# Routing scores of a conditioned expert layer: from split operands on the whole TensorE array to plain f32 on its four quarters

## The chip, the cores and the metric

The kernel runs on one core of a Trainium2 chip. The metric is the device time of one execution in microseconds. TensorE does the matrix products, VectorE and ScalarE the elementwise work, GpSimd and SyncE issue transfers. The names PE, DVE, ACT, POOL and SP in the profile are TensorE, VectorE, ScalarE, GpSimd and SyncE. PSUM is the memory that TensorE writes, eight banks of 512 f32 columns on 128 partitions; SBUF is the memory from which it reads.

## What is computed

The input x has 128 items of 64 channels by 1024 positions, all f32. Each item has a condition index that picks one of 16 matrices of 64 by 64. The result of that product goes, as 8192 rows of length 1024, through a layer of 64 experts of rank 16: the rows are scored, the best 16 experts chosen, their softmax weights multiply the up-projected row, which is then projected down; x is added.

```
y      = einsum('bct,bcd->bdt', x, weights[cond])      # conditioning
xf     = y.reshape(8192, 1024)
scores = xf @ Wr.T                                     # routing, 8192 x 64
gates  = softmax of the 16 largest scores of a row, 0 elsewhere
h      = einsum('nd,krd->nkr', xf, A)                  # up, 64*16 = 1024 wide
out    = x + 2.0 * einsum('nkr,kdr->nd', h * gates, B) # down
```

## The kernel before

The 8192 rows are 16 groups of 512, taken in pairs: eight rounds, called r or q in the code. A group's conditioned y stands in SBUF transposed, as blocks of 128 of the 1024 positions by 512 rows. b11 and b12 hold the first and second half of group 0, b21 and b22 those of group 1.

A round conditions y in eight steps (BATCH: which group and which pair of position blocks a step has). `condition` makes a step's two blocks with 32 f32 products of 64x64 by 64 columns, each on one quarter of the TensorE array: the quarter is set by the partitions from which an operand is read (upper or lower half) and to which the result is written. The results go to banks 0 and 1 of bank_bc. ScalarE copies them to b11 and so on (`batch`, first part), then rounds the copy to f32r into the high half of a slot (`batch`, second part), and VectorE puts the remainder into the low half (`batch_lo`). The slots serve the up-products; for group 1, whose plain blocks no up-product reads from the split, the split goes to tmp_hl and only routing reads it.

`route` scores a step. The router's weights wr_t hold, for each position block, the high part of the 64 experts' weights in columns 0 to 63 and the low part in 64 to 127. Four matmuls over the whole array, 128x128 by 512 columns f32r, add the step to bank 2 (group 0) or bank 3 (group 1) of bank_bc: rows 0 to 63 of the bank get the high part's product, rows 64 to 127 the low part's. After four steps `scores_out` copies the bank to sg0, `scores_by_rows` transposes it with four matmuls, and `rows_of` adds the two halves into rows2, from which VectorE picks the experts (`gating`).

The up-projection of a pair is done in seven products by Strassen's scheme in Winograd's form. Product j has four rows m, each twelve matmuls of 128x128 by 512 f32r columns (`up_product`). Products 0, 2, 4 and 6 write bank_a, 1, 3 and 5 write bank_bc, so the odd ones share their banks with conditioning and routing. VectorE forms the sums of blocks (`up_combine`: S1 = b21 + b22, S3 = b11 - b21 into b21, S2 = S1 - b11 into b11, S4 = b12 - S2 into b12; each in two halves), ScalarE and VectorE split them (`up_hi`, `up_lo`). Since S3, S2 and S4 overwrite b21, b11 and b12, they come after the last read of those blocks.

The order on each engine is written out by hand. On TensorE, steps 1 to 4 of round r+1 stand behind the rows of product 6 of round r, steps 5 to 7 behind rows 0 to 2 of product 0, and step 0 behind product 5. The transposes of a tile of B (`turn_b`, by halves through banks 2 and 3) and of the gates (`turn_gates`, bank 3) stand there too. Round 0 has another order, since A's tiles are transposed ahead of it. All engines meet through counters: y_ps (step conditioned), y_kept (copied out), y_hid and y_lod (split), y_used (routed), s_out (scores in sg0), st_ps (transposed), rows_out (in rows2), bt_out and gt_out (B tile and gates copied out).

When all rounds are done, the down-projection runs over 32 pairs of row tiles with seven products each (`product`, line 1236), on other buffers.

## Time and profile before

| | us |
|---|---|
| three runs | 1416.39, 1419.44, 1421.74 |
| median | 1419.44 |
| the profiled execution | 1416.44 |
| its span, first to last instruction | 1414.8 |
| TensorE busy in the span | 1395.1 |
| VectorE, ScalarE, GpSimd busy | 896.1, 496.0, 76.6 |

Durations come from the one profiled execution. "Busy" of TensorE counts time in which at least one matmul is in flight; matmuls overlap, so the duration of one (0.39 us for 512 columns) is longer than the distance between two (0.23 us). What a matmul costs in a row of others is read from the chain of waits, which gives time by distance. The ends of matmuls are modelled by the profiler, the starts are recorded. Products of plain f32 show as two records each.

### The profile page before, as it was taken

Reading aid. Unit: us, or ns where it says so; the run is one execution under the profiler, and the core shown is the slowest. Engines: PE = TensorE matmul, PEld = TensorE weight load, DVE = VectorE, ACT = ScalarE, POOL = GpSimd, SP = SyncE. Lnnn points to the kernel's source line nnn. Section 1 sums busy time; section 2 is a strip of 40 time slices with the busy share of each in tenths; the row PEclk is TensorE's granted clock in tenths of the full one; section 3 lists DMA queues with packets and bytes.
Section 4 is the critical chain, followed back from the end, with each engine's and each line's share of the span. In section 5 each row is a group of like instructions: output and inputs, shape, how many; then the busy total and the mean of one; then the engine's idle time right before and its main releaser. Section 6 shows DMA issues by size and latency. Waiting matters only on the chain.

```text
span 1414.8 us, 25014 instructions
## 1 busy us (share of the span) xinstructions
PE 1395.1 (99%) x9960; PEld 1143.0 (81%) x9960; DVE 896.1 (63%) x1468; ACT 496.0 (35%) x705; POOL 76.6 (5%) x134
## 2 busy tenths in 40 slices
PE   7999999999999999999999999999999999999999
PEld 6788888888888888888888778888888888888887
DVE  4792762844835627528449786677776667777664
ACT  5545435344354254353345421222222122222211
POOL 1210101002002011020000000000000000000000
PEclk9999999999999999999999999999999999999999
DMA  7225235133342153341437866666666666666561
GB/s 251 79 75 174 93 107 179 48 127 114 121 160 75 64 177 108 111 159 46 142 120 246 308 211 224 225 221 229 226 221 210 214 226 221 229 226 223 209 213 60
DMA packets 157682, 235.99 MB, mean 167 GB/s; under 512 B 9982, under 2 KB 120446, under 8 KB 156030
## 3 DMA queue, kind: packets, MB, share of 16 engines
q1 hardware_dynamic: 153118, 231.31, 47.3%
q0 software_dynamic: 3840, 1.97, 0.5%
q8 instruction: 79, 1.29, 0.4%
q10 hardware_dynamic: 608, 1.11, 0.3%
q14 instruction: 37, 0.30, 0.1%
HBM read 156.76 MB, written 77.59 MB: 166 GB/s over the span
## 4 chain that ended last, share of the span: by engine, by line
PE 95%; DVE 3%; issue 1%; SPq 1%; ACT 0%; DMA 0%; DVEq 0%; ACTq 0%
PE bank_a L1197 24%; PE chain_a L1236 24%; PE bank_bc L1197 18%; PE chain_c L1236 12%; PE chain_b L1236 6%; PE bank_bc L1135 5%; PE bank_bc L1149 3%; PE bank_bc L1150 2%; PE bank_bc L1111 1%; DMA w_f<-in_L_ffn_A 0%; PE bank_bc L1157 0%; DVE b L839 0%; DVE w L819 0%; DVE p L908 0%; DVE op L934 0%
## 5 line engine op out<-in xcount | busy, mean ns | idle before, releaser
L1197 PE MATMUL bank_a<-slot,w 128*128 128x512 f32 x1536 | 366.8, 392 | 1.7 <-DVE slot L844 1.5
L1236 PE MATMUL chain_a<-w,op 128*128 128x512 f32 x1536 | 364.5, 389 | 2.4 <-DVE io L945 1.5
L1236 PEld LDWEIGHTS chain_a<-w,op 128*128 128x128 f32 x1536 | 288.0, 188 | 63.4 <-DVE io L945 2.4
L1197 PEld LDWEIGHTS bank_a<-slot,w 128*128 128x128 f32 x1536 | 285.9, 188 | 64.8 <-DVE slot L844 5.1
L1197 PE MATMUL bank_bc<-slot,w 128*128 128x512 f32 x1152 | 270.3, 391 | 1.9 <-DVE rows L788 1.3
L1197 PEld LDWEIGHTS bank_bc<-slot,w 128*128 128x128 f32 x1152 | 215.0, 188 | 47.1 <-DVE rows L788 1.7
L1236 PE MATMUL chain_c<-w,op 128*128 128x512 f32 x768 | 184.5, 389 | 0.0
L1236 PEld LDWEIGHTS chain_c<-w,op 128*128 128x128 f32 x768 | 144.2, 188 | 29.9
L945 DVE TENSOR_TENSOR io<-chain_a,io 128x512 f32<-128x512 f32 x128 | 88.2, 689 | 119.1 <-PE chain_a L1236 118.9
L680 ACT ACTIVATE op<-p 128x512 fp32r<-128x512 f32 x96 | 57.1, 626 | 300.0 <-DVE p L908 237.4
L680 ACT ACTIVATE op<-s 128x512 fp32r<-128x512 f32 x128 | 80.5, 632 | 147.4 <-PE chain_a L1236 70.9
L776 DVE TENSOR_TENSOR tmp_hl<-b,tmp_hl 128x1024 fp32r<-128x1024 f32 x32 | 39.2, 1226 | 117.0 <-ACT tmp_hl L603 117.0
L591 ACT ACTIVATE b<-bank_bc 128x512 f32<-128x512 f32 x128 | 69.6, 596 | 95.1 <-PE bank_bc L1135 95.1
L638 ACT ACTIVATE slot<-b 128x1024 fp32r<-128x1024 f32 x64 | 65.0, 1054 | 106.6 <-PE bank_a L1197 55.8
L776 DVE TENSOR_TENSOR slot<-b,slot 128x1024 fp32r<-128x1024 f32 x32 | 39.2, 1224 | 95.8 <-ACT slot L603 95.8
L844 DVE TENSOR_TENSOR slot<-b,slot 128x1024 fp32r<-128x1024 f32 x64 | 77.1, 1235 | 27.3 <-ACT slot L638 27.3
L1236 PE MATMUL chain_b<-w,op 128*128 128x512 f32 x384 | 92.2, 389 | 0.0
L934 DVE TENSOR_TENSOR op<-s,op 128x512 fp32r<-128x512 f32 x128 | 87.2, 681 | 0.2 <-ACT op L680 0.2
L1236 PEld LDWEIGHTS chain_b<-w,op 128*128 128x128 f32 x384 | 72.1, 188 | 14.9
L285 POOL DMA_DIRECT2D w_pair<-in_L_cond_weights x120 | 62.2, 518 | 399.9 <-PE bank_bc L1135 382.3
L1135 PEld LDWEIGHTS bank_bc<-w_pair,x_in 64*64 64x64 f32 x4096 | 65.6, 135 | 22.3 <-issue 22.3
L945 DVE TENSOR_TENSOR io<-chain_c,io 128x512 f32<-128x512 f32 x64 | 44.2, 691 | 53.6 <-PE chain_c L1236 53.6
(78 smaller groups left out, 1110.7 us busy)
## 6 DMA issues: line engine op xcount, KB each, us to landing
x_in<-in_x SPq DMA_DIRECT2D x64, 512.0 KB, 4.1
p<-h_dram SPq DMA_DIRECT2D x32, 1024.0 KB, 7.8
gt<-g_dram SPq DMA_DIRECT2D x256, 128.0 KB
io<-in_x SPq DMA_DIRECT2D x32, 1024.0 KB, 5.3
out<-io SPq DMA_DIRECT2D x31, 1024.0 KB, 3.9
h_dram<-out_t SPq DMA_DIRECT2D x96, 256.0 KB, 2.1
h_dram<-out_u SPq DMA_DIRECT2D x8, 1024.0 KB, 5.0
b_stage<-in_L_ffn_B SPq DMA_DIRECT2D x8, 512.0 KB, 4.1
```

Of the source, the lines that this page charges most:

```text
L285: eng.dma_start(w_pair[h * C:(h + 1) * C, gi, t, :], w_cond[bass.ds(w, 1), :, :].rearrange("o c d -> (o c) d")).then_inc(w_landed if r + g ...
L591: last = nc.scalar.activation(by_item(block_[:, i, :]), conditioned(i), ACT.Copy)
L638: nc.scalar.activation(slot(p, half)[:, 0, :, :], halves(Y_BLOCK[j], half), ACT.Copy).then_inc(op_hid, 1)
L680: nc.scalar.activation(op[n % SLOTS][:, 0, :, :], p_block(q, j), ACT.Copy).then_inc(d_hid, 1)
L776: nc.vector.tensor_tensor(to[:, 1, :, :], batch_block(r, k), to[:, 0, :, :].bitcast(F32), ALU.subtract).then_inc(y_lod, 1)
L844: nc.vector.tensor_tensor(slot(p, half)[:, 1, :, :], halves(Y_BLOCK[p % PROD], half), slot(p, half)[:, 0, :, :].bitcast(F32), ALU.subtract ...
L934: nc.vector.tensor_tensor(op[n % SLOTS][:, 1, :, :], p_block(q, j), op[n % SLOTS][:, 0, :, :].bitcast(F32), ALU.subtract).then_inc(d_lod, 1)
L945: nc.vector.tensor_tensor(io[q % IOS][:, tile, ds], chain_of(q, j), io[q % IOS][:, tile, ds], ALU.add).then_inc(o_done, 1)
L1135: last = nc.tensor.matmul(bank_bc[fs, h, (c * TILES + t) * C:(c * TILES + t + 1) * C], x_in[rs, k % 2, t, c * P + f * C:c * P + (f + 1) * ...
L1149: nc.tensor.matmul(bank_bc[:, 2 + gi, :], wr_t[:, c, :], hl[:, 0, i, :], start=(c == 0), stop=False)
L1197: last = nc.tensor.matmul(up_bank(j, m), w7[j][:, a, c, m * P:(m + 1) * P], o[:, b, c % 2, :], start=(first and c == 0 and i == 0), stop=( ...
L1236: last = nc.tensor.matmul(chain_of(q, j), o[:, a, kt, :], w[:, b, kt, :], start=(first and kt == 0 and i == 0), stop=(kt == HK - 1 and i = ...
```

## The change

Routing is done with the plain f32 blocks. wr_t is now f32 and holds the 64 experts' weights once. A step has two position blocks i and two halves h of their 128 positions; `route` makes one product for each of the four combinations, on four quarters: 64 positions by 64 experts, 512 columns. Half h goes to bank 2 + h, block i to partitions 64i to 64i + 63. So a group's scores are spread over two banks, and both groups use the same two, one after the other. `keep_scores` (ScalarE) copies bank 2 to sg0 and `add_scores` (VectorE) adds bank 3 to it. The transposes of the scores go to bank 1 (group 0) and bank 3 (group 1).

The splits of group 1's blocks go away, with tmp_hl; `batch` becomes `keep` and `batch_hi`, and group 0's four splits are the only ones. All eight rounds have the steps in the order of the groups. On TensorE a routing step stands right behind a conditioning step, two steps or more behind its own; the second half of the B tile goes through bank 2 too, and `turn_gates` moves from behind row 0 of product 6 to the end of product 5.

```diff
-        BATCH = [[(0, 0), (0, 1), (1, 0), (0, 2), (1, 1), (0, 3), (1, 2), (1, 3)]]
-        BATCH += [[(0, 0), (0, 1), (1, 0), (1, 1), (0, 2), (0, 3), (1, 2), (1, 3)]] * (UPAIRS - 1)
+        BATCH = [(gi, pair) for gi in range(2) for pair in range(4)]
...
-            def batch(r, k):
+            def keep(r, k):
...
-                gi, pair = BATCH[r][k]
-                if gi == 0:
-                    if r > 0 and pair in (0, 2):
-                        act.wait_ge(m_ps, HK * (PROD * r + pair // 2 - 1))
-                elif pair == 0:
-                    if r > 0:
-                        act.wait_ge(hu_stored, 16 * r)
-                else:
-                    act.wait_ge(y_used, STEPS8 * r + BATCH[r].index((1, pair - 1)) + 1)
-                act.wait_ge(y_kept, n + 1)
-                nc.scalar.activation(batch_split(r, k)[:, 0, :, :], block_, ACT.Copy).then_inc(y_hid, 1)
...
+            def batch_hi(r, k):
+                act.wait_ge(y_kept, STEPS8 * r + k + 1)
+                if r > 0 and k in (0, 2):
+                    act.wait_ge(m_ps, HK * (PROD * r + k // 2 - 1))
+                nc.scalar.activation(batch_split(r, k)[:, 0, :, :], batch_block(k), ACT.Copy).then_inc(y_hid, 1)
+
+            def keep_scores(r, gi):
+
+                act.wait_ge(y_used, STEPS8 * r + 4 * gi + 4)
                 if gi == 1:
                     act.wait_ge(st_ps, 2 * r + 1)
                 elif r > 0:
                     act.wait_ge(gt_stored, 32 * r)
-                nc.scalar.activation(sg0[:, :], bank_bc[:, 2 + gi, :], ACT.Copy).then_inc(s_out, 1)
+                nc.scalar.activation(sg0[:, :], bank_bc[:, 2, :], ACT.Copy).then_inc(s_kept, 1)
...
+            def add_scores(r, gi):
+
+                dve.wait_ge(y_used, STEPS8 * r + 4 * gi + 4)
+                dve.wait_ge(s_kept, 2 * r + gi + 1)
+                nc.vector.tensor_tensor(sg0[:, :], bank_bc[:, 3, :], sg0[:, :], ALU.add).then_inc(s_out, 1)
...
                     if j == 0:
-                        batch_lo(q, 5)
                         if q == 0:
                             weights_lo(0, 1)
-                        batch_lo(q, 6)
-                        batch_lo(q, 7)
-                        rows_of(q, 0)
-                        if q == 0:
-                            weights_lo(0, 2)
-                    if j == 1:
+                        else:
+                            batch_lo(q, 2)
+                            batch_lo(q, 3)
+                        add_scores(q, 0)
                         up_combine(q, S1, 0)
                         up_combine(q, S3, 0)
                         up_combine(q, S2, 0)
+                    if j == 1:
+                        rows_of(q, 0)
+                        add_scores(q, 1)
+                        if q == 0:
+                            weights_lo(0, 2)
                         up_combine(q, S1, 1)
+                        up_combine(q, S3, 1)
                         rows_of(q, 1)
                         up_lo(p + 1, 0)
-                        up_combine(q, S3, 1)
                         up_combine(q, S2, 1)
...
-                        pe.wait_ge(gt_out, n)
+                        pe.wait_ge(bt_out, 2 * n + 1)
...
             def route(r, k):
-                gi, pair = BATCH[r][k]
-                pe.wait_ge(y_lod, STEPS8 * r + k + 1)
-                if pair == 0 and r > 0:
-
-                    pe.wait_ge(bt_out, 2 * r + 1 + gi)
-                hl = batch_split(r, k)
-                for i in range(2):
-                    c = 2 * pair + i
-                    nc.tensor.matmul(bank_bc[:, 2 + gi, :], wr_t[:, c, :], hl[:, 0, i, :], start=(c == 0), stop=False)
-                    last = nc.tensor.matmul(bank_bc[:, 2 + gi, :], wr_t[:, c, :], hl[:, 1, i, :], start=False,
-                                            stop=(c == DC - 1))
+
+
+
+                gi, pair = BATCH[k]
+                pe.wait_ge(y_kept, STEPS8 * r + k + 1)
+                if pair == 0:
+                    if gi == 1:
+                        pe.wait_ge(s_out, 2 * r + 1)
+                    elif r > 0:
+
+                        pe.wait_ge(bt_out, 2 * r + 2)
+                        pe.wait_ge(gt_out, r)
+                for h, i in ((0, 0), (1, 1), (0, 1), (1, 0)):
+                    rs = slice(h * C, (h + 1) * C)
+                    last = nc.tensor.matmul(bank_bc[i * K:(i + 1) * K, 2 + h, :], wr_t[rs, 2 * pair + i, :],
+                                            batch_block(k)[rs, i, :], start=(pair == 0), stop=(pair == 3))
                 last.then_inc(y_used, 1)
...
                                 condition(0, 3)
+                                route(0, 0)
                             elif m == 1:
                                 condition(0, 4)
+                                route(0, 1)
                                 route(0, 2)
-                                route(0, 3)
                                 condition(0, 5)
                             elif m == 2:
-                                route(0, 4)
+                                route(0, 3)
                                 condition(0, 6)
                             else:
-                                route(0, 5)
                                 condition(0, 7)
-                                route(0, 6)
+                                for k in (4, 5, 6, 7):
+                                    route(0, k)
                                 scores_by_rows(0, 0)
-                        elif j == 0 and m < 3:
-                            condition(q, 5 + m)
-                            route(q, 4 + m)
                         elif j == 0:
-                            scores_by_rows(q, 0)
+                            if m < 3:
+                                condition(q, 5 + m)
+                                route(q, 3 + m)
+                            else:
+                                route(q, 6)
+                                route(q, 7)
+                                scores_by_rows(q, 0)
                         if j == 1 and m == 0:
-                            route(q, 7)
-                        if j == 1 and m == 1:
                             scores_by_rows(q, 1)
                         if more and j == 5 and m == 3:
                             condition(q + 1, 0)
                             turn_b(q + 1, 0)
+                            turn_gates(q)
                         if more and j == 6:
                             condition(q + 1, 1 + m)
-                            route(q + 1, m)
+                            if m == 0:
+                                turn_b(q + 1, 1)
+                            else:
+                                route(q + 1, m - 1)
```

What stands in a row on TensorE around the end of product 0 in round 1, in the kernel before. w7_0 and w7_1 are the weights of products 0 and 1, ident the identity of a transpose.

```order
L1197 MATMUL bank_a<-slot2,w7_0 128x512 [waits t_out]
L1197 MATMUL bank_a<-slot2,w7_0 128x512 x5
L1197 MATMUL bank_a<-slot3,w7_0 128x512 x6
L1157 MATMUL bank_bc<-ident,sg0 128x128 [waits s_out]
L1157 MATMUL bank_bc<-ident,sg0 128x128 x3
L1197 MATMUL bank_bc<-slot0,w7_1 128x512 [waits y_lod,y_kept]
L1197 MATMUL bank_bc<-slot0,w7_1 128x512 x5
L1197 MATMUL bank_bc<-slot1,w7_1 128x512 [waits y_lod]
L1197 MATMUL bank_bc<-slot1,w7_1 128x512 x5
L1149 MATMUL bank_bc<-tmp_hl,wr_t 128x512 [waits y_lod]
```

The same place in the changed kernel, from the step before the last row of product 0 on.

```order
L1134 MATMUL bank_bc<-w_pair,x_in 64x64 x31
L1154 MATMUL bank_bc<-b21,wr_t 64x512 [waits y_kept]
L1154 MATMUL bank_bc<-b21,wr_t 64x512 x3
L1206 MATMUL bank_a<-slot2,w7_0 128x512 [waits t_out]
L1206 MATMUL bank_a<-slot2,w7_0 128x512 x5
L1206 MATMUL bank_a<-slot3,w7_0 128x512 x6
L1154 MATMUL bank_bc<-b22,wr_t 64x512 [waits y_kept]
L1154 MATMUL bank_bc<-b22,wr_t 64x512 x3
L1154 MATMUL bank_bc<-b22,wr_t 64x512 [waits y_kept]
L1154 MATMUL bank_bc<-b22,wr_t 64x512 x3
L1164 MATMUL bank_bc<-ident,sg0 128x128 [waits y_kept,s_out]
L1164 MATMUL bank_bc<-ident,sg0 128x128 x3
```

Routing steps 6 and 7 have come ahead of product 1 and stand together, with up-product matmuls ahead of them and transposes behind.

The same stretch of the program on VectorE in the kernel before, from the last splits on.

```order
L776 TENSOR_TENSOR tmp_hl<-b22,tmp_hl 128x1024 [waits y_hid] x2
L786 COPY rows2<-bank_bc 128x256 [waits bt_stored,st_ps]
L788 TENSOR_TENSOR rows2<-bank_bc,rows2 128x256
L839 TENSOR_TENSOR s1<-b21,b22 128x1024 [waits s_made,bt_ps,y_kept]
L839 TENSOR_TENSOR b21<-b11,b21 128x1024 [waits y_lod,s_made]
L839 TENSOR_TENSOR b11<-s1,b11 128x1024 [waits y_lod,s_made]
L839 TENSOR_TENSOR s1<-b21,b22 128x1024 [waits s_made,y_kept]
L786 COPY rows2<-bank_bc 128x256 [waits st_ps]
L788 TENSOR_TENSOR rows2<-bank_bc,rows2 128x256
L844 TENSOR_TENSOR slot2<-b11,slot2 128x1024 [waits op_hid]
```

And in the changed kernel.

```order
L775 TENSOR_TENSOR sg0<-bank_bc,sg0 128x512 [waits s_kept,y_used]
L840 TENSOR_TENSOR s1<-b21,b22 128x1024 [waits s_made,bt_ps,y_kept]
L840 TENSOR_TENSOR b21<-b11,b21 128x1024 [waits y_used,s_made]
L840 TENSOR_TENSOR b11<-s1,b11 128x1024 [waits y_lod,y_used,s_made]
L784 COPY rows2<-bank_bc 128x256 [waits bt_stored,st_ps]
L786 TENSOR_TENSOR rows2<-bank_bc,rows2 128x256
L775 TENSOR_TENSOR sg0<-bank_bc,sg0 128x512 [waits s_kept,y_used]
L840 TENSOR_TENSOR s1<-b21,b22 128x1024 [waits s_made,y_kept]
L840 TENSOR_TENSOR b21<-b11,b21 128x1024 [waits y_used,s_made]
L784 COPY rows2<-bank_bc 128x256 [waits st_ps]
L786 TENSOR_TENSOR rows2<-bank_bc,rows2 128x256
L845 TENSOR_TENSOR slot2<-b11,slot2 128x1024 [waits op_hid]
```

The first three combinations now stand ahead of the first rows_of (copy and add into rows2), a sum of scores stands ahead of them and another ahead of the fourth combination, and the second rows_of comes one combination later.

## Rows read from the trace of the kernel before

**Rows 1.** Page: busy time us, share of the span, instructions of each engine.

```profile
PE 1395.1 (99%) x9960; PEld 1143.0 (81%) x9960; DVE 896.1 (63%) x1468; ACT 496.0 (35%) x705; POOL 76.6 (5%) x134
```

**Rows 2.** Waits of TensorE: who waited for whom, us in total, times, longest.

```profile
PE bank_a L1080 <- DMA wr_stage<-in_L_ffn_Wr: 8.3, 1, 8.3
...
PE bank_a L1197 <- DVE slot L844: 1.5, 1, 1.5
...
PE bank_bc L1197 <- DVE rows L788: 1.3, 1, 1.3
```

**Rows 3.** Windows, one round: length, busy by engine, granted clock, DMA share, GB/s.

```profile
304.10:400.80 96.70, 96.67 (x905) 78.57 (x904) 52.83 (x106) 40.97 (x57) 9.30 (x17) 1.00 0.38 126
```

**Rows 4.** Chain of waits in a round: start, us on the chain, engine and line.

```profile
305.24 0.59 PE bank_bc L1111 x4
...
326.60 2.73 PE bank_a L1197 x12
329.33 1.09 PE bank_bc L1135 x64
330.42 0.43 PE bank_bc L1149
330.85 0.23 PE bank_bc L1150
...
331.55 2.73 PE bank_a L1197 x12
...
347.38 0.23 PE bank_bc L1149
...
348.29 2.72 PE bank_bc L1197 x12
351.01 0.44 PE bank_bc L1157 x4
...
358.31 0.03 issue
```

**Rows 5.** Line 1135: timelines cut at 329.42 and 329.94, then the line's records.

```profile
329.26 0.34 PE L1135 MATMUL bank_bc<-w_pair,x_in 64*64 64x64 f32 x8
...
329.26 0.87 PE L1135 MATMUL bank_bc<-w_pair,x_in 64*64 64x64 f32 x44
...
L1135 PE MATMUL bank_bc<-w_pair,x_in x4096: 217/218/268, 17.0 to 726.8; 64*64 64x64 f32 x196
...
  issue: 22.3, 64
```

**Rows 6.** Groups by line: busy us, mean ns of one, idle before.

```profile
L591 ACT ACTIVATE b<-bank_bc 128x512 f32<-128x512 f32 x128 | 69.6, 596 | 95.1 <-PE bank_bc L1135 95.1
L839 DVE TENSOR_TENSOR b<-b 128x1024 f32<-128x1024 f32 x32 | 39.1, 1221 | 0.5
L603 ACT ACTIVATE tmp_hl<-b 128x1024 fp32r<-128x1024 f32 x32 | 33.9, 1060 | 3.2 <-ACT b L591 0.4
L852 DVE TENSOR_TENSOR out_u<-bank_bc,out_u 128x512 f32<-128x512 f32 x32 | 21.7, 688 | 35.5 <-PE bank_bc L1197 35.5
L819 DVE TENSOR_TENSOR w<-w_f,w 128x2048 fp32r<-128x2048 f32 x14 | 32.0, 2287 | 7.9 <-ACT w L628 7.9
L577 ACT ACTIVATE b_out<-bank_bc 128x512 f32<-128x512 f32 x14 | 16.3, 1161 | 0.0
L611 ACT ACTIVATE sg<-bank_bc 128x512 f32<-128x512 f32 x16 | 9.5, 591 | 25.6 <-PE bank_bc L1150 25.6
```

**Rows 7.** Timelines of TensorE and VectorE in round 0: start, length, instruction, idle before.

```profile
50.10 0.60 PE L1157 MATMUL bank_bc<-ident,sg 128*128 128x128 f32 x4
...
61.60 3.02 PE L1197 MATMUL bank_bc<-slot,w 128*128 128x512 f32 x12 [1.29 <-DVE rows L788]
...
67.48 7.77 PE L1197 MATMUL bank_a<-slot,w 128*128 128x512 f32 x33 [1.50 <-DVE slot L844]
...
61.12 0.42 DVE L788 TENSOR_TENSOR rows<-bank_bc,rows 128x256 f32<-128x256 f32 x1
```

More of the change, by code:

```diff
@@ L90, in conditioned_moe_kernel @@
             x_in = sb(u_ctx, "x_in", [P, 2, TILES, 2 * P])
-            wr_t = sb(u_ctx, "wr_t", [P, DC, P], F32R)
+            wr_t = sb(u_ctx, "wr_t", [P, DC, K])
             w_pair = sb(u_ctx, "w_pair", [P, 2, TILES, C])
@@ L301, in load_x @@
                         sp.wait_ge(bw_stored[i], 16 * (B_COMBINED[r - 1] + 1))
-                gi, pair = BATCH[r][k]
+                gi, pair = BATCH[k]
                 g = 2 * r + gi
@@ L575, in b_evict @@
                     act.wait_ge(topk, 2 * STEPS * n)
-                bank = bank_a[:, 2 + half, :] if n == 0 else bank_bc[:, 2 + half, :]
+                bank = bank_a[:, 2 + half, :] if n == 0 else bank_bc[:, 2, :]
                 nc.scalar.activation(b_out[:, :].rearrange("p (q j) -> p j q", j=DC)[:, half * JB:(half + 1) * JB, :],
@@ L643, in copy_out @@
                 if j == 2:
-                    if m == 0:
-                        act.wait_ge(y_used, STEPS8 * (q + 1))
-                        if q > 0:
-                            act.wait_ge(hu_stored, 16 * q)
+                    if m == 0 and q > 0:
+                        act.wait_ge(hu_stored, 16 * q)
                 elif q > 0 or j > 0:
@@ L690, in _ @@
             weights_hi(0, 0)
-            batch(0, 0)
+            keep(0, 0)
+            batch_hi(0, 0)
             for m in (4, 5):
                 a_evict(m)
-            batch(0, 1)
+            keep(0, 1)
+            batch_hi(0, 1)
             for m in (6, 7):
                 a_evict(m)
-            batch(0, 2)
+            keep(0, 2)
+            batch_hi(0, 2)
             for q in range(UPAIRS):
@@ L740, in _ @@
                     if j == 5 and more:
-                        batch(q + 1, 0)
+                        keep(q + 1, 0)
+                        batch_hi(q + 1, 0)
                         b_evict(q + 1, 0)
+                        gates_out(q)
                     if not more:
@@ L1015, in _ @@
                     if more and j == 6:
-                        for k in (1, 2, 3, 4):
-                            batch_lo(q + 1, k)
+                        batch_lo(q + 1, 1)
                     if not more:
@@ L1103, in turn_b @@
                 else:
-                    bank = bank_bc[:, 2 + half, :]
+                    bank = bank_bc[:, 2, :]
                     if half == 0:
@@ L1155, in scores_by_rows @@
                 pe.wait_ge(s_out, 2 * r + gi + 1)
+                if gi == 0:
+                    pe.wait_ge(y_kept, STEPS8 * (r + 1))
                 for t in range(TILES):
-                    last = nc.tensor.transpose(bank_bc[:, 2 + gi, t * P:(t + 1) * P], sg0[:, t * P:(t + 1) * P],
+                    last = nc.tensor.transpose(bank_bc[:, 1 + 2 * gi, t * P:(t + 1) * P], sg0[:, t * P:(t + 1) * P],
                                                ident[:, :])
@@ L1290, in _ @@
                             turn_b(q + 1, 0)
+                            turn_gates(q)
                         if more and j == 6:
                             condition(q + 1, 1 + m)
-                            route(q + 1, m)
-                        if j == 6 and m == (0 if more else 3):
+                            if m == 0:
+                                turn_b(q + 1, 1)
+                            else:
+                                route(q + 1, m - 1)
+                        if not more and j == 6 and m == 3:
                             turn_gates(q)
-                        if more and j == 6 and m == 1:
-                            turn_b(q + 1, 1)
             for q in range(PAIRS):
```

93 lines of the change are left out of this document (43 added, 50 removed).

## The prediction, made before the changed kernel ran

> **What bounds the kernel now.** The page first: TensorE is busy for 99% of the span [rows 1], and at a granted clock of 1.00, its 2.4 GHz level [rows 3]. The list of waits then says how little is left between its instructions: after the start, nothing over 1.5 us, and the two large ones that stand inside the up-projection are one wait of 1.5 us and one of 1.3 us [rows 2]. They come once, in round 0 (a round is the work on one pair of groups, eight in all) [rows 7]. From round 1 on a round takes 96.70 us, of which TensorE is busy for 96.67 [rows 3]. So the time is the sum of what TensorE issues. An operation that VectorE or ScalarE is spared is worth nothing, unless it ends one of the waits in round 0, and every nanosecond on TensorE counts. The down-projection, the second half of the span, has no line in the diff.
>
> The chain of waits gives the price list of a round. Twelve matmuls of an up-product take 2.72 to 2.73 us, 0.227 each. A conditioning step is 1.09. The four routing matmuls behind it are 0.43 + 3 x 0.23; the step that stands behind an up-product has 0.23 four times [rows 4]. So routing itself is 4 x 0.23 = 0.92 us a step, and 0.20 is paid by whatever full-array matmul comes first behind conditioning on quarters (0.43 - 0.23). Before transposes this is 0.59 - 0.44 = 0.15 [rows 4].
>
> **Routing, unsplit.** There are 64 steps (8 rounds of 8). Removed: 256 full-array matmuls, 64 x 0.92 = 58.9 us. Added: 64 x 4 products on 64x64 quarters, 512 columns each. No row shows one. The nearest is conditioning: f32 on the same four quarters, 32 products of 64 columns, 8 per quarter, thus 8 x 64 = 512 columns per quarter, what a routing step brings to a quarter too, in one product. The trace has 64 records for the 32 products, two passes each (4096 for 64 steps) [rows 5]. At 329.42 eight of them had started and at 329.94 forty-four, 36 in 0.52 us, which is four per 0.058 us [rows 5]. If the four are one pass in each quarter, a pass of 64 columns takes 0.058, some 0.053 of it streaming at two cycles a column at 2.4 GHz and 0.005 on top. A routing step is then two passes of 512 columns in every quarter at once: 2 x (0.427 + 0.005) = 0.87 us. The upper bound by these rows is a whole conditioning step, 1.09, since it has as many columns; the lower one is the case that the 0.058 is not streaming but the weight load that each pass carries, and a column takes one cycle: 2 x (0.213 + 0.005) = 0.44. I take 0.87, because the transposes, also f32, need 0.44 for four of 128 columns, 0.109 for 128, which is 0.85 ns or two cycles a column [rows 4]. Sum: 64 x (0.87 - 0.92) = **-3.2 us**; with the ends, -31 and +11.
>
> **Going into and out of quarters.** From one up-product row to the next across a conditioning and a routing step is 2.73 + 1.09 + 0.43 + 3 x 0.23 = 4.94. Less 2.72 for the up-product, 0.92 for routing and 16 x 0.058 = 0.93 for the pace of conditioning, 0.37 is left for the two changes of array shape. The weight loads tell the same: idle 22.3 us before 64 stretches, 0.35 each [rows 5]. The change does not abolish this. Before, every conditioning step is one stretch: 64. After, the code order shows 7 in round 0 and 9 in each later round: routing steps 6 and 7 stand behind the last row of product 0 with no conditioning ahead of them, a ninth stretch. 7 + 7 x 9 = 70. So 6 x 0.37 = +2.2. Two more stretches a round now end in transposes, which cost 0.15 instead of 0.20: 16 x -0.05 = -0.8. Together **+1.4 us**. Transposes, gates and B tiles are as many as before.
>
> **Waits in round 0.** The 1.29 us wait is for rows_of of group 1, which VectorE ended at 61.54 after four combinations of 1.22 us had run ahead of it; the 1.50 us one is for the second half of the next operand, behind the same queue [rows 7]. In the new order three of the combinations run in product 0, since VectorE has lost four of its eight splits, and rows_of (group 0) and the second sum come before the fourth. By durations of [rows 6] from the end of routing step 7 (about 50.3: the transposes stood at 50.10 [rows 7], with one step of 0.87 more ahead of them now, seven that are 0.05 shorter and one change of shape of 0.37 fewer): transposes to 50.9, rows_of to 51.9, second sum at 0.69 (the price of a PSUM add) to 52.6, weights_lo (2.28) to 54.9, two combinations to 57.3, rows_of to 58.2. TensorE asks for it about 59.5. The operand is ready at 63.2 and asked for at 63.7, by a hair. **-2.8 us**, and the wait of 0.03 us that repeats in product 2 of each later round [rows 4] goes, -0.2. If the cover fails, at most these 3.0 come back. That wr_t is ready earlier at the start is worth nothing; the A tiles' transposes were not waiting for it.
>
> **The new waits.** Both groups now share banks 2 and 3, so routing step 4 waits until group 0 is out: ScalarE copies bank 2 (0.59 us), VectorE adds bank 3 (about 0.69). Queued behind that step on TensorE is everything. Step 3 ends, then come an up-product row (2.72), the change into quarters and a conditioning step (1.09), 4.0 us or so. ScalarE first finishes keep of step 5 (2 x 0.596, to 1.4 us after that conditioning, 0.5 after step 3), then copies to 1.1; VectorE ends at 1.9. Slack 2.1 us: free. The second sum is late by nothing either: after the transposes (0.44) ScalarE copies to 0.8, VectorE has rows_of (0.42 + 0.42) and the add, to 1.9 or 2.0, and TensorE has 2.72 of product 1 ahead of the transposes that need it: slack 0.8, the tightest in a round. The wait of the B transposes for the eviction of the first half has an up-product and a conditioning step ahead of it (3.8 us) against 1.09 + 1.06 + 1.16 on ScalarE: slack 0.8 too. turn_gates moves ahead by an up-product and waits for the add of product 5, 0.69 after the product's last row, while conditioning and the B transposes take 1.09 + 0.59. All at **0**. The durations are those of [rows 6]. ScalarE loses 32 splits of 1.06 us, VectorE as many of about 1.22, both off the path.
>
> Sum: -3.2 + 1.4 - 3.0 = **-4.8 us**. The profiled execution took 1416.4, so 1411.6. It stands 3.0 under the median of the three runs (1419.4), so in their terms 1414.6, 0.3% less.
>
> **Two rules of the Trainium skill speak to the 0.87.** The trace first: 64 passes start in 1.09 us, where 64 in a line of 0.053 would need 3.4. "TensorE: Matmul & The Clock Gate", section "The mechanism" under packing, says that matmuls start and end in program order, and only weight loads are pulled ahead. Taken strictly, the second pass of a product holds up the next product: conditioning would need 33 x 0.053 = 1.75 us, and the trace's 1.09 disagrees; a routing step would be 5 passes, 2.1 us, and the sum +76 instead of -5. "FP8 and Floating Point Precision", section "TensorE Precision Notes", says that true FP32 takes four passes through the array; by it, a step is 4 x 0.213 = 0.85 and the low end of 0.44 is excluded.
>
> **Rivals.**
> 1. Staircase. Only half the quarters stream at once and a product's second pass holds up the next product, at one cycle a column. Conditioning would be 33 passes of 0.029, 0.96 us, which the rows allow; a routing step 5 x 0.216 = 1.08. The price is 64 x (1.08 - 0.87) = +13.4: 1428, slower by 0.6%. It decides from 1.06 a step on, where the sum passes +7 us, 0.5%. Against it: the records start as four in 0.02 us and then a pause, not in pairs. 12%.
> 2. Strict order at two cycles a column: 2.13 a step, 64 x 1.26 = +81, 1495. Against it, the pace of conditioning. 5%.
> 3. Weight loads set the pace of conditioning, a pass of 512 columns is 0.22: 64 x -0.43 = -28, 1387. For it: small products, a load for each. Against it, the transposes. 7%.
> 4. The cover in round 0 fails, or a wait with 0.8 us of slack opens for a few tenths a round: +1 to +4, 1416 to 1419, no change. 16%.
> 5. Entry and exit are cheaper next to long products, since the long last pass lets the next weights load: 64 x 0.1, -6: 1408. 8%.
> The forecast, 1411 to 1418, has 52%.
>
> **How the numbers follow.** What the measurement can tell from no change is about 0.5%, 7 us: faster is under 1412.3, slower over 1426.5. Faster: rivals 3 and 5 and a fifth of the forecast's share, 0.25. Slower: rival 1 and 2, 0.17. Within: 0.58. The range goes from 1406 (rival 5) to 1430 (rival 1); outside are rivals 2 and 3 and tails.
>
> **What would show it.** Behind conditioning, a routing step of eight records in 0.87 us, starts four and four, 0.43 apart. Up-product rows after it that begin 0.2 late. A round of about 96.5 us, with 9 stretches of quarters. No wait at product 1 and 2 of round 0. I am wrong if the eight records spread over 1.1 or more, if they end in 0.5, or if TensorE's waits name the sum sg0, b_out or rows.

## The result, and the profile after

| | before | after |
|---|---|---|
| median of the runs | 1417.95 us (6 runs, 1416.39 to 1421.74) | 1408.38 us (6 runs, 1407.38 to 1409.19) |
| profiled execution, its span | 1416.4, 1414.8 us | 1407.4, 1405.7 us |
| one of rounds 1 to 6 | 96.67 us | 96.14 us |

The ratio is 0.9929, with a 95% interval from 0.9914 to 0.9944: faster by 0.7%, 9.6 us. The forecast was 4.8 us less, which counted as no change; the time lies inside the range of 1406 to 1430, near its low end. So the direction was right and half of the gain was not foreseen. By the prediction's own bound of about 7 us, 9.6 is "faster", a case that it gave 0.25.

The page of the changed kernel, first part, answers to [rows 1]:

```profile
PE 1389.3 (99%) x10216; PEld 1105.3 (79%) x10216; DVE 865.0 (62%) x1450; ACT 458.9 (33%) x673; POOL 75.4 (5%) x134
```

TensorE is busy for 5.8 us less, VectorE for 31 and ScalarE for 37 us less. Only the first can shorten the time directly. TensorE's waits (who waited for whom, us in total, times, longest) answer to [rows 2]:

```profile
PE bank_a L1079 <- DMA wr_stage<-in_L_ffn_Wr: 8.3, 1, 8.3
PE chain_a L1245 <- DVE io L946: 1.6, 2, 1.3
PE bank_a L1092 <- DMA w_f<-in_L_ffn_A: 1.5, 2, 1.1
PE chain_a L1245 <- issue: 0.7, 1, 0.7
PE bank_a L1206 <- ACT w_f L561: 0.4, 1, 0.4
PE bank_a L1092 <- ACT w_f L561: 0.4, 1, 0.4
PE bank_bc L1134 <- ACT b L587: 0.3, 1, 0.3
```

The waits for slot and rows are gone. What is left stands at the start of the program or in the down-projection. No line names sg, b_out or the new exchange of banks 2 and 3. The list leaves short stops out (the 0.03 us of [rows 4] stood in no line of the one before either); that the added waits bring none of these is read from the windows that follow, in which TensorE has no idle time.

Windows of round 0 and round 1 (length, busy time of TensorE, its weight loads, VectorE, ScalarE, GpSimd, then the granted clock, DMA share and GB/s), counted from the first up-product of a round to that of the next:

```profile
25.05:126.65 101.60, 101.60 (x1092) 77.73 (x1092) 70.07 (x111) 51.79 (x67) 17.77 (x26) 1.00 0.35 115
126.65:222.79 96.14, 96.14 (x936) 73.77 (x932) 49.80 (x104) 36.30 (x54) 9.49 (x18) 1.00 0.38 128
```

The same windows of the kernel before:

```profile
26.18:133.10 106.92, 103.53 (x1056) 83.57 (x1049) 75.61 (x115) 58.72 (x73) 14.62 (x18) 1.00 0.34 109
133.10:229.75 96.65, 96.61 (x901) 78.53 (x900) 52.84 (x106) 40.96 (x58) 9.32 (x17) 1.00 0.38 126
```

Round 0 gives 5.3 us, and does so although routing step 0 has moved into it from ahead of it; each later round gives 0.5. TensorE now has no idle time in either. The granted clock is 1.00 in all four, so no part of the gain comes from the clock.

The chain of waits inside round 3 of the changed kernel (start, us, what), beside [rows 4]:

```profile
331.79 1.09 PE bank_bc L1134 x64
332.88 0.86 PE bank_bc L1154 x8
333.74 2.96 PE bank_a L1206 x12
336.70 1.88 PE bank_bc L1154 x16
338.58 0.59 PE bank_bc L1164 x4
339.17 2.76 PE bank_bc L1206 x12
341.93 0.44 PE bank_bc L1164 x4
342.37 8.17 PE bank_bc L1206 x36
```

A routing step (line 1154) is eight records in 0.86 us where four full matmuls took 0.92. The way out of quarters, 0.20 before, has moved from the routing step to the row behind it, which takes 2.96 where a row behind a routing step took 2.73 [rows 4]. So half of the 0.06 by which the step is shorter goes again in the row: conditioning, up-product row and routing together are 4.91 us, against 4.94 before. The two steps that stand alone take 1.88 us, and the transposes behind them 0.59 instead of 0.44. Product 2 runs without a break, where [rows 4] has the 0.03 us at 358.31.

The eight records of the step at 332.7, in timelines cut at 333.12 and at 333.16:

```profile
332.70 0.61 PE L1154 MATMUL bank_bc<-b,wr_t 64*64 64x512 f32 x4
```

```profile
332.70 1.04 PE L1154 MATMUL bank_bc<-b,wr_t 64*64 64x512 f32 x8
```

Four start within 20 ns of each other, the other four 0.43 us later. These are the starts "four and four" that the prediction named as its sign.

### The profile page after: what moved, and what is told of

Same layout as the page of the kernel before. It is cut to its first block, busy times and chain, and to the rows that moved or that the text cites. A ratio compares the mean times of both kernels' runs of the same rounds, so it can differ in the third digit from the quotient of the medians.

```text
span 1405.7 us, 25476 instructions
## 1 busy us (share of the span) xinstructions
PE 1389.3 (99%) x10216; PEld 1105.3 (79%) x10216; DVE 865.0 (62%) x1450; ACT 458.9 (33%) x673; POOL 75.4 (5%) x134
## 4 chain that ended last, share of the span: by engine, by line
PE 96%; DVE 1%; ACT 1%; SPq 1%; issue 0%; DMA 0%; DVEq 0%; ACTq 0%
PE bank_a L1206 26%; PE chain_a L1245 24%; PE bank_bc L1206 19%; PE chain_c L1245 12%; PE chain_b L1245 6%; PE bank_bc L1134 5%; PE bank_bc L1154 4%; PE bank_bc L1164 1%; PE bank_bc L1110 1%; DMA w_f<-in_L_ffn_A 0%; DVE p L909 0%; DVE op L935 0%; DVE io L946 0%; PE bank_bc L1217 0%; DVE s L930 0%
## 5 line engine op out<-in xcount | busy, mean ns | idle before, releaser
L281 POOL DMA_DIRECT2D w_pair<-in_L_cond_weights x120 | 62.2, 518 | 405.6 <-PE bank_bc L1134 388.0
L1134 PE MATMUL bank_bc<-w_pair,x_in 64*64 64x64 f32 x4096 | 74.2, 221 | 0.3 <-ACT b L587 0.3
```

Source lines behind the costliest of these rows:

```text
L281: eng.dma_start(w_pair[h * C:(h + 1) * C, gi, t, :], w_cond[bass.ds(w, 1), :, :].rearrange("o c d -> (o c) d")).then_inc(w_landed if r + g ...
L1134: last = nc.tensor.matmul(bank_bc[fs, h, (c * TILES + t) * C:(c * TILES + t + 1) * C], x_in[rs, k % 2, t, c * P + f * C:c * P + (f + 1) * ...
```

## What the runs on the chip showed

**The order of VectorE alone.** Where the saving came from was open: routing on quarters, or the order of VectorE's work that changed with it. The first pair of runs crosses the two. In the kernel before, only VectorE's order was changed:

```diff
                         batch_lo(q, 6)
+                        up_combine(q, S1, 0)
+                        up_combine(q, S3, 0)
+                        up_combine(q, S2, 0)
                         batch_lo(q, 7)
                         rows_of(q, 0)
...
                     if j == 1:
-                        up_combine(q, S1, 0)
-                        up_combine(q, S3, 0)
-                        up_combine(q, S2, 0)
                         up_combine(q, S1, 1)
+                        up_combine(q, S3, 1)
                         rows_of(q, 1)
                         up_lo(p + 1, 0)
-                        up_combine(q, S3, 1)
                         up_combine(q, S2, 1)
```

> The kernel before, with nothing changed but VectorE's order: the first three combinations (S1, S3, S2 of half 0) ahead of the last split and of the first rows_of, and S3 of half 1 one place earlier. Theory W (waits): about two thirds of the gain came from waits, 1.44 + 1.66 + 0.76 us in round 0 and some 0.35 in each of seven later rounds, and VectorE's order alone ended them. Then this gives 6 us without touching routing: 1412 against 1418, rounds of 96.35 instead of 96.67. Theory R (routing): the gain is that of f32 on quarters and of what TensorE no longer issues; then 1417 to 1418 and rounds of 96.67.

Measured: 1409.95 us, against 1416.66 for the kernel before in the same comparison, ratio 0.9948 (0.9936 to 0.9959). The order alone gives 6.7 us with not one routing instruction changed. A later round of it:

```profile
321.58:417.90 96.32, 96.32 (x902) 78.61 (x901) 52.75 (x106) 40.83 (x58) 9.31 (x17) 1.00 0.38 127
```

That is 0.35 us shorter than before's 96.67.

**The new routing with the old order.** The opposite cross: the changed kernel, its VectorE queue put back.

```diff
                         add_scores(q, 0)
-                        up_combine(q, S1, 0)
-                        up_combine(q, S3, 0)
-                        up_combine(q, S2, 0)
-                    if j == 1:
                         rows_of(q, 0)
                         add_scores(q, 1)
                         if q == 0:
                             weights_lo(0, 2)
+                    if j == 1:
+                        up_combine(q, S1, 0)
+                        up_combine(q, S3, 0)
+                        up_combine(q, S2, 0)
                         up_combine(q, S1, 1)
-                        up_combine(q, S3, 1)
                         rows_of(q, 1)
                         up_lo(p + 1, 0)
+                        up_combine(q, S3, 1)
                         up_combine(q, S2, 1)
```

> The changed kernel with VectorE's combinations put back behind both sums of scores and the first rows_of, as they stood before. Theory W: the waits come back and more, since the second sum (0.68) now stands ahead of the combinations too. By hand the second half of product 2's operand is ready some 1.0 us late in every round, and 4 us are lost in round 0: 1416 to 1421 against 1408.4. Theory R: 1408 to 1410.

Measured: 1419.01 us, ratio 1.0013 (1.0005 to 1.0022). The gain is gone. Its waits and one later round:

```profile
PE bank_a L1206 <- DVE slot L845: 5.6, 8, 1.5
PE chain_a L1245 <- issue: 3.0, 1, 3.0
...
PE bank_bc L1206 <- DVE rows L786: 1.0, 1, 1.0
PE bank_bc L1206 <- DVE slot L845: 0.6, 1, 0.6
```

```profile
323.87:421.03 97.16, 96.47 (x936) 73.70 (x932) 49.15 (x104) 36.34 (x54) 9.33 (x17) 1.00 0.37 126
```

TensorE waits in every round for the operand of product 2. The old order costs this kernel more (10.6 us) than it cost the one before (6.7). The stop of 3.0 us on issue, at the start of the down-projection, is not put down to the order, since its length varies from one kernel to the next with either order: 0.9 in the kernel before, 0.7 in the changed one, 2.8 and 1.5 in the two runs that follow. Without it, by the distances between the rounds' first up-products, the old order costs 3.7 us in round 0 and some 0.9 in each later one, 9.9 in all, against 6.3 in the kernel before. In the chain of waits of round 3, rows_of and the second sum stand ahead of the combinations, since now both groups' scores arrive behind the last row of product 0.

The two windows also show what a wait costs. In the last one, the longest of the later rounds, TensorE is idle for 97.16 - 96.47 = 0.69 us, yet the round is 1.02 us longer than 96.14: 0.33 us stand in the busy time. (Most of the others are idle for 0.57 and 0.87 longer: 0.30.) In the kernel before the idle time of a round is 0.03 and the order takes off 0.35: 0.32 again. One line of product 2 in the kernel before, looked at alone from 357.2 to 359.2 (durations of its matmuls in ns, least/median/most), tells where they are:

```profile
L1197 PE MATMUL bank_a<-slot,w x8: 388/392/497, 357.2 to 359.1; 128*128 128x512 f32 x8
```

The matmuls start at 357.92, 358.34, 358.68 and 358.91. The first distance is 0.42 us instead of 0.227, of which only the last 0.03 is listed as idle, as the matmul before is 0.39 long. The matmul behind the stop has 497 ns instead of 388 and the next one starts 0.335 later, and a handful follow at about 0.235. That adds up to the 0.35. The same pair, 496 ns and 0.335, stands behind each stretch of quarters in the changed kernel (333.67 and 334.01): the stream starts again in the same way after a short stop and after a change of shape.

**Round 0 and the later rounds apart.** The new order of the first experiment under a condition:

```diff
-                        up_combine(q, S1, 0)
-                        up_combine(q, S3, 0)
-                        up_combine(q, S2, 0)
+                        if not (q == 0):
+                            up_combine(q, S1, 0)
+                            up_combine(q, S3, 0)
+                            up_combine(q, S2, 0)
```

The other moved lines have the same condition or its opposite.

> The kernel before with VectorE's new order in round 0 alone. With the order in all rounds the gain was 6.7 us. Theory P (each time that TensorE must wait at all, its pause is longer than the idle time listed): the gaps between the starts of TensorE's matmuls tell the cost; in round 0 they are over the normal 0.23 by 3.9 us, so the time is 1416.5 - 3.9 = 1412.6 and the rest of the 6.7 belongs to the later rounds. Rival Q (the 0.03 us a round of the chain of waits is all that the later rounds lose, and round 0 gives the whole gain): 1410.

Measured: 1412.1 us, against 1416.63 before, ratio 0.9972 (0.9963 to 0.9982): 4.5 us less. The interval is 2.6 to 5.2 us, which holds theory P's 3.9 and not rival Q's 6.7. With the condition turned round (the new order in rounds 1 to 7):

```diff
-                        if not (q == 0):
+                        if not (q > 0):
```

> The kernel before with VectorE's new order in rounds 1 to 7 alone. Theory P: 7 x 0.35 = 2.4 us less, 1414.1, and a round of 96.32 instead of 96.67 us. Rival Q: 7 x 0.03 = 0.2 less, 1416.3.

Measured: 1413.77 us, ratio 0.9979 (0.9970 to 0.9988): 2.9 us less. Its round:

```profile
324.97:421.29 96.32, 96.32 (x901) 78.61 (x900) 52.77 (x106) 40.83 (x58) 9.31 (x17) 1.00 0.38 127
```

Theory P holds for both: 7 x 0.35 = 2.4 by the windows, inside the interval of 1.7 to 4.2. The listed 7 x 0.03 = 0.2 is outside it. Round 0 gave 3.84 us in the trace (the first up-product of round 1 came 103.08 us after that of round 0, before 106.92).

**What a routing step costs.** Each set of products issued twice, in either kernel, the second copy into the same bank:

```diff
-                for h, i in ((0, 0), (1, 1), (0, 1), (1, 0)):
+                for again, h, i in [(s, h, i) for s in (0, 1) for h, i in ((0, 0), (1, 1), (0, 1), (1, 0))]:
...
-                                            batch_block(k)[rs, i, :], start=(pair == 0), stop=(pair == 3))
+                                            batch_block(k)[rs, i, :], start=(pair == 0 and not again), stop=(pair == 3 and again == 1))
```

> The changed kernel with the four products of every routing step issued twice in a row into the same bank, so that the scores come out doubled (not the reference's); all else as it was. It prices a routing step with no change of shape in the price. Theory (four quarters at once, two cycles a column): the second set costs what the first does, 0.86 us, so 64 x 0.86 = +55 us: 1407.4 + 55 = 1462. Rival (the 0.86 seen in the chain of waits hides part of the products' tail under what follows, or holds part of the conditioning's): the second set costs 1.0 or more, 1472 or more; or 0.7 and less, 1452.

```diff
-                for i in range(2):
+                for again, i in ((0, 0), (0, 1), (1, 0), (1, 1)):
```

> The kernel before with the four full-array matmuls of every routing step issued twice into the same bank, so that the scores come out doubled (not the reference's). It prices the old step in the same way. Theory: 4 x 0.227 = 0.91 a step, 64 x 0.91 = +58 us over 1416.7: 1475, and a difference of 3 us between what doubling costs in the two kernels, which is what the routing products alone saved. Rival (the old step costs 1.0 or more, and the products saved most of the 9 us): +64 or more, 1481 or more.

Measured: 1462.8 and 1474.65 us. One round of each, of the changed kernel doubled first:

```profile
342.19:445.10 102.91, 102.91 (x1000) 76.23 (x996) 49.15 (x104) 36.45 (x54) 9.35 (x17) 1.00 0.35 119
```

```profile
350.39:454.33 103.94, 103.90 (x934) 84.55 (x932) 52.86 (x106) 41.11 (x58) 9.31 (x17) 1.00 0.35 117
```

Eight more steps take 102.91 - 96.14 = 6.77 us in the one and 103.94 - 96.66 = 7.28 in the other: 0.85 and 0.91 a step. The routing products themselves save 0.06 us a step, 64 x 0.06 = 3.8 us, not the whole gain.

**What the 0.86 is made of.** Three ways to tell whether the four quarters work at once. Two of the four products only:

```diff
-                for h, i in ((0, 0), (1, 1), (0, 1), (1, 0)):
+                for h, i in ((0, 0), (1, 1), (0, 1), (1, 0))[:4 if r == 0 else 2]:
```

> The changed kernel; in rounds 1 to 7 each routing step issues only two of its four products, the two whose quarters share neither rows nor columns, so half of the routing is left out. Theory (four quarters run at once, 0.86 is the two passes of one quarter): two products take as long as four, the step stays at 0.86 us and the time at 1407. Rival (two quarters at a time, one pair behind the other at half the cost): 0.43 a step, 56 x 0.43 = 24 us less: 1383.

Half the columns:

```diff
+                cols = slice(0, BANK if r == 0 else BANK // 2)
...
-                    last = nc.tensor.matmul(bank_bc[i * K:(i + 1) * K, 2 + h, :], wr_t[rs, 2 * pair + i, :],
-                                            batch_block(k)[rs, i, :], start=(pair == 0), stop=(pair == 3))
+                    last = nc.tensor.matmul(bank_bc[i * K:(i + 1) * K, 2 + h, cols], wr_t[rs, 2 * pair + i, :],
+                                            batch_block(k)[rs, i, cols], start=(pair == 0), stop=(pair == 3))
```

> The changed kernel; in rounds 1 to 7 each routing product streams 256 columns instead of 512, so half of the routing is left out. Theory (cost by column, two passes at two cycles a column): 0.43 us a step, 56 x 0.43 = 24 us less: 1383. Rival (a step is held by the loads of its weights or by the change of shape and not by its columns): 0.6 us or more a step, 1393 or more.

Another order of the four:

```diff
-                for h, i in ((0, 0), (1, 1), (0, 1), (1, 0)):
+                for h, i in ((0, 0), (0, 1), (1, 0), (1, 1)):
```

> The changed kernel with the four products of a routing step in another order: both products on the upper rows first, then both on the lower rows, instead of the diagonal pair first. Theory (each quarter has a queue of its own, the four run at once): the step stays at 0.86 us and the time at 1407. Rival (a product holds up the next one on the same rows or columns, and the diagonal order avoids it): steps of 1.0 us or more, 1416 or more.

Measured, one execution each: 1406.15, 1383.49 and 1407.01 us. A routing step in the three, from their chains of waits:

```profile
332.02 0.85 PE bank_bc L1154 x4
```

```profile
314.99 0.43 PE bank_bc L1155 x8
```

```profile
332.35 0.86 PE bank_bc L1154 x8
```

Two products take as long as four, half the columns take half the time, and the order of the four is of no account. Nor do the two products run one behind the other at twice the pace: their first passes start 7 ns apart (331.837 and 331.844) and their second ones 0.43 later (332.269 and 332.276). So the four do run side by side, and a step costs its columns: 0.85 us for 512 of them, 1.66 ns a column. The rows of the 0.43 also rule out that a fixed price (a weight load, the change of shape) holds the step.

**What a change of shape costs.** Six routing steps a round taken away from their conditioning step and put into the middle of the next up-product row, so that each makes a stretch of quarters of its own, 42 more in all:

```diff
                 for c in range(HK):
+                    if c == 2 and middle is not None:
+                        route(*middle)
...
                                 condition(q, 5 + m)
-                                route(q, 3 + m)
...
-                            else:
-                                route(q + 1, m - 1)
```

> The changed kernel with routing steps 0 to 5 of rounds 1 to 7 taken from behind their conditioning steps and put into the middle of the next up-product row: 42 more stretches of quarters, the same work. At 0.37 us a stretch +15.5 us: 1424. If going into and out of quarters is cheaper around the long products of routing (rival 5 of the prediction), +8 or less: 1416. If it costs nothing but the drain that is paid anyway, 1408.

Measured: 1423.86 us, ratio 1.0046 (1.0030 to 1.0061), and a round of

```profile
322.75:421.13 98.38, 98.38 (x938) 73.86 (x932) 49.13 (x104) 36.39 (x53) 9.32 (x18) 1.00 0.37 124
```

2.24 us more for six stretches: 0.373 each, what the prediction read from [rows 4, 5].

**Fewer stretches.** If each costs 0.37, a round with six instead of nine should be faster still. Two conditioning steps and the two routing steps between them are put into one stretch, at the cost of an earlier load and later copies (keep, stores and loads moved to suit):

```diff
                         if more and j == 6:
-                            condition(q + 1, 1 + m)
                             if m == 0:
+                                condition(q + 1, 1)
                                 turn_b(q + 1, 1)
                             else:
-                                route(q + 1, m - 1)
+                                condition(q + 1, 2 * m)
+                                route(q + 1, 2 * m - 2)
+                                route(q + 1, 2 * m - 1)
+                                condition(q + 1, 2 * m + 1)
```

> The changed kernel with six stretches of quarters a round instead of nine in rounds 1 to 7: two conditioning steps with two routing steps between them behind rows 1 to 3 of product 6, routing steps 6 and 7 behind row 0 of product 0. The work is the same. Price of a stretch 0.37 us (0.20 at its end, about 0.14 at its start): 7 x 3 x 0.37 = 7.8 us less, 1400.6, if x and the copies keep up (about 1 us of cover each). Rival: x lands 4.7 us after its issue, which now is 5.7 us ahead at best, so that TensorE waits about 1 us three times a round: 1408 to 1425.

Measured: 1404.7 us (1402.91 to 1406.61), ratio 0.9913 (0.9899 to 0.9926): 3.7 us below the changed kernel's median, the fastest of all the kernels that leave nothing out, but half of what was expected. A round without a pause is

```profile
420.31:515.46 95.15, 95.15 (x940) 75.16 (x933) 46.84 (x100) 36.42 (x53) 9.32 (x17) 1.00 0.31 104
```

0.99 us less than 96.14 for three stretches, 0.33 each. The waits and the chain in two stretches have the rest:

```profile
PE bank_bc L1148 <- issue: 4.1, 8, 1.5
```

```profile
314.20 1.09 PE bank_bc L1148 x64
315.29 1.72 PE bank_bc L1168 x16
317.01 0.57 PE bank_bc L1148 x39
317.59 0.29 issue
317.88 0.58 PE bank_bc L1148 x25
318.46 2.94 PE bank_a L1220 x12
```

```profile
217.18 0.29 issue
217.47 0.81 PE bank_bc L1148 x38
218.27 1.51 issue
219.78 0.62 PE bank_bc L1148 x23
```

TensorE stops eight times in its conditioning steps, for 4.1 us in all, and waits for nothing that this view shows. Two of the stops are in the second step of a stretch, as at 317.59, and six at or in the first, with the longest among them. For four of them, 2.4 us together, the records of the transfers in the same trace point to the cause. One queue brings instructions, in packets of 16 KB:

```profile
q8 instruction: 81, 1.33, 0.4%
```

There are 81 of them here and 79 in the kernel before, about one for every 256 of TensorE's matmuls and weight loads in each. The stops that end at 117.79, 219.78, 317.88 and 696.90 stand 256 such instructions apart or a multiple of that (to within one), and each ends 1.36 to 1.44 us after the packet before it landed (116.36, 218.42, 316.52, 695.54). So there the next instructions seem to come late, because small products use them up fast: 128 in the 1.09 us of a conditioning step, 24 in a row of up-product. No run changed this alone. The other four stops, 1.6 us together, stand ahead of the first product of a stretch and at no such place; their cause is open.

## Why the prediction was half right

**Routing unsplit, -3.2: right.** 0.87 a step was forecast and is 0.86 in the chain, 0.85 by doubling; the old step is 0.92 or 0.91. 64 x 0.06 = 3.8 us. The step's eight records start four and four, 0.43 apart, as forecast. The reading of conditioning as four quarters at once with two cycles a column is what two products in 0.85, 256 columns in 0.43 and the order of no account show. The staircase (1.08) and the strict order (2.13) fall by the same rows, and so does the case of 0.44. The Trainium skill's page "TensorE: Matmul & The Clock Gate", section "The mechanism", has matmuls start and end in program order; taken strictly for products on different quarters, that asks for an estimated 2.1 us, and the trace disagrees with 0.86. By the Trainium skill's page "FP8 and Floating Point Precision", section "TensorE Precision Notes", true FP32 takes four passes through the array; an estimate from that is 0.85 us for 512 columns, and the trace agrees with 0.85 and 0.86.

**Into and out of quarters, +1.4: right in the main.** The price of a stretch is 0.37 [rows 4, 5], 0.373 in the run with 42 more and 0.33 in the one with 21 fewer. The exits into transposes cost 0.15. The trace has 70 stretches, as forecast, and 15 more exits into transposes, where the forecast had 16. What the forecast took as 0.20 throughout, the way out onto a row of the up-product, is 0.23 (2.96 - 2.73). Rival 5, a cheaper entry next to long products, falls: steps of 0.86 in the middle of up-product rows pay the full 0.373.

Both terms together are 3.8 - 1.4 = 2.4 us of gain. From the kernel before with the new order alone to the changed kernel the spans go from 1408.3 to 1405.7, 2.6 us (forecast 1.8). That is a weak check, since the medians, from different comparisons, are only 1.6 apart (1409.95 and 1408.38). A later round is a better one: -0.35 for the wait, 8 x -0.06 for routing, +0.37 for the ninth stretch, 2 x -0.05 for the exits make -0.56; measured is 96.67 - 96.14 = 0.53. The 0.03 on each way out is not in this sum; with its six of them it would be -0.38, so prices that are rounded like these give a round to within some 0.15 us.

**The waits, -3.0: the step that failed.** That they would go, and that nothing new would come in their place, was right; their size was 6.3 us in the traces (3.84 in round 0, 7 x 0.35 later), and 6.7 by the run of the order alone. Three things were missing from the term, all of one kind: idle time was taken as the cost. In round 0 there was a third wait, which the sum of 2.8 left out, though the list of waits before has a line for it (among those that [rows 2] skips). That line, and the wait in the timeline of TensorE before, in product 3:

```profile
PE bank_bc L1197 <- DVE slot L844: 0.6, 1, 0.6
```

```profile
77.89 1.39 PE L1197 MATMUL bank_bc<-slot,w 128*128 128x512 f32 x5 [0.60 <-DVE slot L844]
```

It came from the same late queue of VectorE, and the prediction stopped at the first two. Then each stop costs about 0.32 us on top of its idle time, three times in round 0: 1.3 + 1.5 + 0.6 + 3 x 0.32 = 4.4, of which the run of the order gave 3.84 and kept one gap at product 3 (0.52 us from start to start instead of 0.23). And the 0.03 us in product 2 of each later round [rows 4], priced at 0.2 in all, was the visible end of a stop of 0.35: 2.4 us. The two runs that have the order in round 0 alone and in the later rounds alone bear this out with 4.5 and 2.9 us.

**The new waits, 0: right.** TensorE waits for none of them. VectorE in round 0, after routing step 7:

```profile
50.67 0.42 DVE L784 COPY rows<-bank_bc 128x256 f32<-128x256 f32 x1 [0.58 <-PE bank_bc L1164]
51.17 0.42 DVE L786 TENSOR_TENSOR rows<-bank_bc,rows 128x256 f32<-128x256 f32 x1
51.51 0.68 DVE L775 TENSOR_TENSOR sg<-bank_bc,sg 128x512 f32<-128x512 f32 x1
52.11 2.28 DVE L817 TENSOR_TENSOR w<-w_f,w 128x2048 fp32r<-128x2048 f32 x1
54.31 1.22 DVE L840 TENSOR_TENSOR s<-b 128x1024 f32<-128x1024 f32 x1
55.56 1.22 DVE L840 TENSOR_TENSOR b<-b 128x1024 f32<-128x1024 f32 x1
56.70 0.42 DVE L784 COPY rows<-bank_bc 128x256 f32<-128x256 f32 x1
57.19 0.43 DVE L786 TENSOR_TENSOR rows<-bank_bc,rows 128x256 f32<-128x256 f32 x1
...
61.01 1.23 DVE L845 TENSOR_TENSOR slot<-b,slot 128x1024 fp32r<-128x1024 f32 x1 [1.12 <-ACT slot L630]
```

The forecast had the second sum done at 52.6, rows_of at 58.2 and the operand at 63.2; they came at 52.2, 57.6 and 62.2. TensorE asked for the operand at 63.2, so the cover that it called a hair's breadth was 1 us, and rival 4 did not come about.

**The whole.** With waits at -6.3 the forecast's own sum would have been -3.2 + 1.4 - 6.3 = -8.1, 1411.3 in terms of the three runs known beforehand, a gain of 0.6%. Of the 6.2 us between the forecast's 1414.6 and the measured 1408.38, 4.8 are the gain that was not foreseen and the rest is the kernel before itself, whose median was 1419.4 in three runs and 1417.95 in six. That the time lies inside the range is owed to the range's width, since rival 5, which gave its low end, did not come about. The case "faster" had a chance of 0.25, and no rival in it was about the price of the waits: rival 4 let them cost more, and none let them have cost more before than was listed.

## What to carry to other kernels

On an engine that is busy for 99%, price a stop by the distance between the starts of the instructions on both sides of it and by the length of the next few, not by the idle time that is listed, and count the stops of every later product that the same late queue feeds. When a change also reorders another engine's queue, run that order alone: here it was two thirds of the gain and needed none of the rest. The 68 us of VectorE's and ScalarE's work that the change also takes away lay beside the path: the order alone ended the waits with all of that work still in place.

## What the runs showed of the hardware that was not expected

- A semaphore wait that shows 0.03 us of idle time costs TensorE 0.35 us; one that shows 0.69 costs 1.02. The difference of 0.32 stands in the busy time: the next matmul starts 0.42 us behind the last instead of 0.23, takes 497 ns instead of 388, and is followed after 0.335.
- Four f32 products of 64 rows by 64 columns of the array, 512 columns streamed, take 0.86 us on four quarters, two of them take 0.85: a quarter that is left empty brings nothing.
- With two conditioning and two routing steps in one stretch of quarters TensorE pauses eight times, up to 1.5 us, 4.1 in all, with no releaser in the profile. Four of the pauses stand where a new group of 256 instructions begins and end 1.36 to 1.44 us after a packet of the instruction queue landed.
